# First keys one sequence at a time on two engines, other operation pairs on GpSimd, a fourth weights buffer and a new written order

**Profiler page.** The page is one execution under the profiler, slowest core; times in us unless marked ns, Lnnn a source line. Parts: engine busy times, 40 slices in busy tenths (PEclk is TensorE's granted clock), DMA queues, the critical chain, the costliest instruction groups (busy, mean ns, idle before and its releaser), DMA issues.

```text
span 270.3 us, 6215 instructions
## 1 busy us (share of the span) xinstructions
PE 248.2 (92%) x2061; PEld 178.3 (66%) x2061; DVE 193.5 (72%) x497; ACT 161.9 (60%) x648; POOL 119.5 (44%) x182
## 2 busy tenths in 40 slices
PE   8699989999999999989897878899999999999990
PEld 3345557645675777656574635677689888889880
DVE  1959999998998999999999999937686421101122
ACT  3478889889998768876723351248555637813210
POOL 0128344182338496354839988446247030000306
PEclk9979999999999999999999999999999999999996
DMA  6991000000000006100000000000000000000001
GB/s 161 397 329 34 0 4 4 0 2 1 5 0 2 1 2 242 72 2 1 0 2 4 0 2 1 2 1 2 0 2 0 21 2 0 0 0 2 19 0 40
DMA packets 4237, 9.22 MB, mean 34 GB/s; under 512 B 711, under 2 KB 2542, under 8 KB 4078
## 3 DMA queue, kind: packets, MB, share of 16 engines
q1 hardware_dynamic: 4206, 8.83, 9.4%
HBM read 8.30 MB, written 0.52 MB: 33 GB/s over the span
## 4 chain that ended last, share of the span: by engine, by line
PE 71%; DVE 15%; ACT 5%; issue 5%; POOL 3%; POOLq 0%; DVEq 0%
PE ps L1138 19%; PE ps L952 9%; PE ps L943 7%; PE ps L1130 5%; PE ps L962 5%; ACT probs L569 3%; PE ps L930 3%; PE ps L931 2%; DVE nmax L669 2%; PE ps L996 2%; POOL X L537 2%; PE ps L927 2%; PE ps L1148 2%; DVE weightsT L691 2%; DVE bd L730 2%
## 5 line engine op out<-in xcount | busy, mean ns | idle before, releaser
L569 ACT ACTIVATE probs<-ps,nmax 128x128 f32<-128x128 f32 x256 | 90.0, 387 | 9.3 <-DVE nmax L669 7.8
L569 ACT ACTIVATION_READ_ACCUMULATOR probs<-ps,nmax 128x1 f32 x256 | 58.0, 226 | 0.0
L1138 PE MATMUL ps<-hid,wh 128*128 128x256 f32 x256 | 56.9, 380 | 0.0
L1138 PEld LDWEIGHTS ps<-hid,wh 128*128 128x128 f32 x256 | 48.2, 190 | 7.1 <-issue 0.8
L530 POOL TENSOR_TENSOR rstd<-vpe,mhalf 128x2 f32<-128x2 f32 x24 | 17.1, 714 | 80.0 <-DVE vpe L790 79.8
L669 DVE TENSOR_REDUCE nmax<-ps 128x4 f32<-128x512 f32 x64 | 41.7, 679 | 3.9 <-PE ps L943 3.7
L537 POOL TENSOR_SCALAR X<-Z,mv,rstd 128x128 f32<-128x128 f32 x48 | 38.5, 810 | 2.1
L952 PE MATMUL ps<-ident,probs 128*128 128x128 f32 x256 | 36.4, 276 | 0.7 <-DVE outT L779 0.7
L952 PEld LDWEIGHTS ps<-ident,probs 128*128 128x128 f32 x256 | 29.1, 141 | 8.7 <-issue 2.7
L648 ACT ACTIVATE hid<-ps,cols 128x256 f32<-128x256 f32 x32 | 13.2, 472 | 25.7 <-PE ps L1138 25.6
L943 PE MATMUL ps<-bd,statT 32*128 32x512 f32 x192 | 27.4, 639 | 0.3 <-POOL bd L495 0.2
(11 more groups left out here) (132 smaller groups left out, 395.7 us busy)
## 6 DMA issues: line engine op xcount, KB each, us to landing
wh<-in_wh SPq DMA_DIRECT2D x1, 2048.0 KB, 8.9
rows<-in_rows SPq DMA_DIRECT2D x1, 576.0 KB, 5.6
wh<-in_xT SPq DMA_DIRECT2D x2, 256.0 KB, 3.7
X<-in_X SPq DMA_DIRECT2D x1, 512.0 KB, 6.1
ctxT<-in_ctxT SPq DMA_DIRECT2D x1, 512.0 KB, 6.9
wh<-in_maskI SPq DMA_DIRECT2D x1, 512.0 KB, 7.7
gT<-in_gT SPq DMA_DIRECT2D x1, 512.0 KB, 8.2
wi<-in_wi SPq DMA_DIRECT2D x1, 512.0 KB, 7.0
```

Source lines behind the costliest of these rows:

```text
L569: last = act.activation(probs[:, u % 3, S * h:S * (h + 1)], scores_ps(n, i)[:, S * h:S * (h + 1)], ACT.Exp, bias=nmax[:, u % (2 * GROUPS), ...
L1138: last = pe.matmul(bank[:, 2 * S * half:2 * S * (half + 1)], wh[:, layer - 1, c, o:o + 128], hid[layer - 1][:, j % 2, c, :], start=(c == 0 ...
```

**Starting point.**

| | us |
|---|---|
| median of 3 runs | 271.83 (271.77 to 272.28) |
| profiled execution | 272.12 |
| its span in the trace | 270.3 |

**Computes.**

```python
def layer0(x, ctx):                      # x: (8, 128, 128)
    x = layernorm(x + attention(x, x, causal))              # core A0: softmax attention
    x = layernorm(x + attention(x, ctx, mask) * fside)      # core A1: weights scaled by fside
    x = layernorm(x + experts_top2(x))                      # router, 8 low-rank experts
def layer1(x, ctx):
    x = layernorm(x + fsmn_memory(x @ W1 + b1) @ W2 + b2)   # by a Fourier transform over time
    x = layernorm(x + retention(x, ctx))                    # core RET: decay instead of softmax
    x = layernorm(x + ternary_ffn(x))                       # 128 -> 512 -> 512 -> 128, gated
```

**Patch.** Keys and queries of the first four sequences are projected in pieces: `firstK.b` (128 columns, one sequence) and `firstQ.j` (256 columns, two). VectorE writes the key blocks of sequences 0 and 2, ScalarE those of 1 and 3. The first half of the transposed input comes in two loads, so the first inputs are three. `probs` gets a fourth buffer. On GpSimd `bd` is written with multiply and multiply (the second by 1.0) instead of a single multiply, and `apply` with add and multiply, for which VectorE makes the negated mean. The lists of all engines are in a new order.

```diff
+PROBS = 4
+FIRST = 4
...
     "PE": (
-        "projK.0.0 projQ0.0 M.0.0 M.0.1 M.0.2 M.0.3 S.0 projV.0.0 M.1.0 M.1.1 T.0.0 projK.0.1 projQ0.1 M.1.2 T.0.1 "
...
+        "firstK.0 firstQ.0 M.0.0 firstK.1 M.0.1 firstK.2 M.0.2 M.0.3 S.0 M.1.0 projV.0.0 projK.0.1 M.1.1 projQ0 T.0.0 "
+        "projK.1.0 M.1.2 M.1.3 S.1 T.0.1 T.0.2 M.2.0 M.2.1 T.0.3 T.1.0 firstQ.1 T.1.1 M.2.2 firstK.3 M.2.3 S.2 T.1.2 "
...
     "ACT": (
-        "projQ0.0 exp.0.0 exp.0.1 exp.0.2 projQ0.1 projK.0.1 exp.0.3 exp.1.0 exp.1.1 exp.1.2 rT.0 exp.1.3 exp.2.0 "
...
+        "firstQ.0 firstK.1 exp.0.0 exp.0.1 projK.0.1 exp.0.2 projQ0 exp.0.3 projK.1.0 exp.1.0 exp.1.1 exp.1.2 "
+        "firstQ.1 firstK.3 exp.1.3 exp.2.0 rT.0 exp.2.1 exp.2.2 exp.2.3 rT.1 exp.3.0 exp.3.1 exp.3.2 rT.2 exp.3.3 "
...
     "DVE": (
-        "projK.0.0 max.0.0 max.0.1 projV.0.0 max.0.2 max.0.3 copy.0.0 masks copy.0.1 max.1.0 max.1.1 projV.1.0 "
...
+        "firstK.0 firstK.2 max.0.0 max.0.1 max.0.2 projV.0.0 max.0.3 copy.0.0 masks max.1.0 max.1.1 copy.0.1 copy.0.2 "
...
     "POOL": (
...
-        "apply.4.3 rstd.5.1 apply.5.1 rstd.5.2 apply.5.2 rstd.5.3 apply.5.3"
...
+        "rstd.5.1 apply.5.0 apply.5.1 rstd.5.2 apply.5.2 rstd.5.3 apply.5.3"
...
-        probs = sb("probs", [128, 3, HG * S])
+        probs = sb("probs", [128, PROBS, HG * S])
...
-            sp.dma_start(xT0[:, 0:512], t["xT0"][:, 0:512]).then_inc(first["xT0"], 16)
+            sp.dma_start(xT0[:, 0:256], t["xT0"][:, 0:256]).then_inc(first["xT0a"], 16)
             load("cols", "bfc")
+            sp.dma_start(xT0[:, 256:512], t["xT0"][:, 256:512]).then_inc(first["xT0b"], 16)
...
                 for i in range(HG):
                     last = pool.tensor_scalar(bd[:, 2 * j:2 * j + 2, i, :], pair(src, j).rearrange("p (b s) -> p b s", b=2),
-                                              col("head", i), None, ALU.mult)
+                                              col("head", i), 1.0, ALU.mult, ALU.mult)
...
-                        last = pool.tensor_scalar(X[:, b, :], Z[:, b, :], mv[:, m, b, 0:1], rstd[:, m, b:b + 1], ALU.subtract, ALU.mult)
+                        last = pool.tensor_scalar(X[:, b, :], Z[:, b, :], nmean[:, m, b:b + 1], rstd[:, m, b:b + 1], ALU.add, ALU.mult)
...
-                if u >= 3:
-                    wait_misc(act, ("T", SOFT[(u - 3) // GROUPS], (u - 3) % GROUPS))
+                if u >= PROBS:
+                    wait_misc(act, ("T", SOFT[(u - PROBS) // GROUPS], (u - PROBS) % GROUPS))
...
+                elif kind == "firstK":
+                    b, = arg
+                    bank = ready(op)
+                    act.wait_ge(consts, 1)
+                    for i in range(HG):
+                        last = act.activation(bd[:, b, i, :], bank[:, 0:S], ACT.Identity, bias=bkh[:, i:i + 1], scale=col("head", i))
+                    last.then_inc(first_keys[1], 1)
+                elif kind == "firstQ":
+                    j, = arg
+                    bank = ready(op)
+                    act.wait_ge(consts, 1)
+                    act.activation(pair(statT[:, 0, :], j), bank[:, 0:2 * S], ACT.Identity, bias=bqs[:, 0:1],
+                                   scale=SCALE).then_inc(first_queries, 1)
...
             dve.wait_ge(ld["cols"], 16)
+            dve.tensor_scalar(bkh[:, :], cols[:, COLS["head"]:COLS["head"] + HG], col("bk0"), None, ALU.mult)
...
-                elif kind == "projK":
-
-                    bank = ready(op)
-                    for b, n in ((0, 1), (1, 1), (2, 2)):
-                        for i in range(HG):
-                            last = dve.tensor_scalar(bd[:, b:b + n, i, :], bank[:, S * b:S * (b + n)].rearrange("p (b s) -> p b s", b=n),
-                                                     col("bk0"), col("head", i), ALU.add, ALU.mult)
-                        last.then_inc(bd_ready[b // 2], 1)
+                elif kind == "firstK":
+                    b, = arg
+                    bank = ready(op)
+                    for i in range(HG):
+                        last = dve.tensor_scalar(bd[:, b, i, :], bank[:, 0:S], col("bk0"), col("head", i), ALU.add, ALU.mult)
+                    last.then_inc(first_keys[0], 1)
...
                     dve.wait_ge(stats_ready, stats_of(n, j))
+                    dve.tensor_scalar(nmean[:, m, 2 * j:2 * j + 2], mv[:, m, 2 * j:2 * j + 2, 0], -1.0, None, ALU.mult)
...
             def quad_scores(n):
 
                 core, b = QUADS[n]
-                pe.wait_ge(bd_ready[b // 2], bd_value(core, b))
-                pe.wait_ge(statT_ready[core], b // 4 + 1 if core != A1 else b // 2 + 1)
+                if core == A0 and b < FIRST:
+                    pe.wait_ge(first_keys[b % 2], b // 2 + 1)
+                    pe.wait_ge(first_queries, b // 2 + 1)
+                else:
+                    pe.wait_ge(bd_ready[b // 2], bd_value(core, b))
+                    pe.wait_ge(statT_ready[core], {A0: 1, A1: b // 2 + 1, RET: b // 4 + 1}[core])
```

More of the change, by code:

```diff
@@ L150, in make_programs @@
             for engine, line in ORDER.items()}
-MISC_USES = dict(T=1, PV=1, rT=1, y=1, xT=1, projQ1=1, projK=1, projV=1, projK4=2, projQ0=1, route=1, gatedT=1, experts=1, foldV=1,
+MISC_USES = dict(T=1, PV=1, rT=1, y=1, xT=1, projQ1=1, firstK=1, firstQ=1, projK=1, projV=1, projK4=2, projQ0=1, route=1, gatedT=1, experts=1, foldV=1,
                  projP=1, memY=1, projQ4=2, silu=1, spread=1, retY=1, ffY=1, dft=1, idft=1, freqW=1, ff=1)
@@ L213, in build @@
         mv = sb("mv", [128, 5, B, 2])
+        nmean = sb("nmean", [128, 5, B])
         vpe = sb("vpe", [128, 5, B])
@@ L272, in build @@
         bqs = sb("bqs", [128, 2])
+        bkh = sb("bkh", [128, HG])
         ident = sb("ident", [128, 128])
@@ L282, in build @@
         ld = {name: sem(f"loaded_{name}") for name in t if name != "out"}
-        first = {name: sem(f"loaded_first_{name}") for name in ("w0", "xT0")}
+        first = {name: sem(f"loaded_first_{name}") for name in ("w0", "xT0a", "xT0b")}
         warm_ready = sem("warm_ready")
@@ L301, in build @@
         q4_cos, q4_sin = sem("q4_cos"), sem("q4_sin")
+        first_queries = sem("first_queries")
+        first_keys = [sem("first_keys_even"), sem("first_keys_odd")]
         bd_ready = [sem(f"bd_ready{j}") for j in range(PAIRS)]
@@ L378, in bd_value @@
         def bd_value(core, b):
-            if b >= 2:
-                return core + 1
-            return b + 1 if core == A0 else core + 2
+            return core + 1 if b >= FIRST else core
         def stat_no(n, j):
@@ L422, in taken @@
             kind, arg = op[0], op[1:]
+            if kind == "firstK":
+                return first_keys[arg[0] % 2], arg[0] // 2 + 1
+            if kind == "firstQ":
+                return first_queries, arg[0] + 1
+            if kind == "projQ0":
+                return statT_ready[0], 1
             if kind == "projK":
-                return (bd_ready[1], 1) if arg == (0, 0) else (kT_ready[arg[0]], arg[1] + 1 if arg[0] else 1)
+                return kT_ready[arg[0]], arg[1] + 1 if arg[0] else 1
             if kind == "ff":
@@ L443, in taken @@
                 return (q4_cos, q4_sin)[k], arg[0] + 1
-            one = dict(projQ0=statT_ready[0], projQ1=statT_ready[1], route=routed, gatedT=gatedT_ready, projP=p_ready,
+            one = dict(projQ1=statT_ready[1], route=routed, gatedT=gatedT_ready, projP=p_ready,
                        silu=silu_ready, spread=sd_ready, freqW=wfreq_ready, foldV=wvc_ready, dft=prod_ready, idft=mem_ready,
@@ L472, in _ @@
             sp.wait_ge(vals_ready[0], 2)
-            sp.wait_ge(statT_ready[0], 2)
+            sp.wait_ge(first_queries, FIRST // 2)
+            sp.wait_ge(statT_ready[0], 1)
             load("wh")
@@ L565, in exps @@
                 act.wait_ge(negmax, u + 1)
-                if u >= 3:
-                    wait_misc(act, ("T", SOFT[(u - 3) // GROUPS], (u - 3) % GROUPS))
+                if u >= PROBS:
+                    wait_misc(act, ("T", SOFT[(u - PROBS) // GROUPS], (u - PROBS) % GROUPS))
                 for h in range(HG):
-                    last = act.activation(probs[:, u % 3, S * h:S * (h + 1)], scores_ps(n, i)[:, S * h:S * (h + 1)], ACT.Exp,
+                    p = probs[:, u % PROBS, S * h:S * (h + 1)]
+                    last = act.activation(p, scores_ps(n, i)[:, S * h:S * (h + 1)], ACT.Exp,
                                           bias=nmax[:, u % (2 * GROUPS), h:h + 1],
@@ L584, in _ @@
                                    bias=col("bk0" if c == 0 else "bk1")).then_inc(kT_ready[c], 1)
-                elif kind == "projQ0":
-                    h, = arg
+                elif kind == "firstK":
+                    b, = arg
                     bank = ready(op)
                     act.wait_ge(consts, 1)
-                    act.activation(statT[:, 0, 512 * h:512 * (h + 1)], bank, ACT.Identity, bias=bqs[:, 0:1],
+                    for i in range(HG):
[7 more added lines that the diff above has]
```

(26 more changed lines are left out.)

**Effect.** Faster: a run takes 0.58% less time than it did.

| | before | after |
|---|---|---|
| median, same chip, 6 runs each | 271.75 us (271.43 to 272.28) | 270.15 us (269.29 to 270.24) |
| profiled execution, and its span | 272.12, 270.3 us | 270.19, 268.4 us |
| on a second chip, 25 and 12 runs | 271.71 us | 270.95 us |

The ratio is 0.9942 with a 95% interval of 0.9914 to 0.997 on the first chip and 0.9977 (0.9949 to 1.0005) on the second. So the change is faster by 0.6% on the first chip, little more than a third of the 1.6% that was forecast, and by 0.2% on the second, where the interval includes no change. The times of both kernels lie in groups that go with the mean granted clock of the run. On the two chips of the experiments 18 of 54 runs of before had a clock of 0.992 or more and took 269.43 to 270.52 us; the other 36 had 0.990 or less and took 271.14 to 272.20 us.

A forecast was written before the change was run, and what follows sets the result against it. The prediction took TensorE and VectorE together to bound the kernel, with VectorE pacing from 120 to 180 us. It summed 271.8 - 1.7 (head) - 1.3 (tail) - 1.3 (middle) = 267.5 us, with 264.2 to 270.8 us holding it 8 times in 10.

The forecast's parts named there:

- the head: Start of the kernel: first exponential near 8.3 us, 3 us earlier, about 1.3 us given back at the mask; 1.7 us counted.
- the middle: Between layers: faster GpSimd normalisations and key blocks, fourth weights buffer; 1.3 us of 8.5 us TensorE gaps recovered, least certain.
- The tail: Last chain on GpSimd: add and multiply about 450 ns instead of 810, negated means give back 0.1 us; 1.3 us counted.
- The way to the other side: GpSimd pairs no faster, new order makes VectorE wait for loads and banks: 272.8 us; chance of slower 0.07.

**Why the forecast was right in direction and wrong in size.**

The forecast was 267.5 us: 1.7 us from an earlier first exponential, 1.3 us from a shorter tail on GpSimd, 1.3 us from fewer TensorE gaps in the middle.

**The main cause of the measured gain is the TensorE clock at 12 to 18 us; what the change saves elsewhere it loses again.** In the profile before TensorE waits 2.08 us for the first exponentials at 10.7 to 12.8 us, and the granted clock then falls to the 1.2 GHz level: 0.50 from 14 to 16 us, 1.00 in the profile after. Four matmuls take 3.52 us there, against 1.88 us at the upper level. The kernel before with nothing but five matmuls in that wait, whose results nobody reads, took 270.30 us, 0.9961 (0.9938 to 0.9984) of before: 1.4 us, where the whole change brought 1.6 us on one chip and 0.8 us on another. Its second sequence came 1.76 us earlier, and the span was 1.7 us shorter. In the changed order the wait at that place is short: TensorE is busy for 1.64 of the 2 us from 10 to 12 us, before for 0.69. The forecast held nothing of this, so what it got of the gain from here is luck.

That the fall costs this time and that filling the wait removes it is shown: all 12 runs with the filled wait had a clock of 0.992 or more, of before only 7 of 25 on that chip. The wait alone does not bring the fall, though. The old order with only the new operation pairs on GpSimd waited 2.46 us at the same place in its profile, and the clock stayed at 1.00. Its first four matmuls had taken 1.88 us, while before they took 3.19. In the kernel with the filled wait they took 3.06 us, and the clock did not fall. So in these single traces the fall stands only where slow first matmuls and an unfilled wait of 2 us come together; that both are needed is not shown, nor why an execution starts slowly.

The Trainium skill, in TensorE: Matmul & The Clock Gate, section HAM oscillation, says that a wait inside a matmul kernel can bring the clock down to the half level, so that the next matmuls start slowly. The trace agrees in kind: the fall stands behind a wait, and filling the wait removed it. The page's own case waits for DMA; this one waits for ScalarE.

**At an even clock the change is worth about nothing.** Before, in its 18 runs with a clock of 0.992 or more, took 269.43 to 270.52 us, twelve of them 269.67 or less. After, in its 10 runs of 0.993 or more, took 269.26 to 270.24 us. This compares runs grouped by their clock over several chips, so it bounds the worth to some tenths of a microsecond and no closer. The traces show where the parts go (us; start of VectorE's operation, and the end of the span):

| | before | wait filled | new pairs alone | changed kernel |
|---|---|---|---|---|
| first row maximum, third sequence | 25.79 | 24.04 | 23.09 | 23.05 |
| last row maximum | 131.1 | 129.4 | 129.4 | 129.9 |
| scaling of the last but one group of outputs | 261.40 | 259.74 | 259.33 | 260.59 |
| end of the span | 270.3 | 268.6 | 267.1 | 268.4 |

Against the kernel with the filled wait the changed kernel is 1.0 us ahead at the third sequence, 0.85 us behind at the scaling, and wins 1.05 us after it: 0.2 us in all. The clock is the other 1.7 us between the two spans. Two of the three terms of the forecast failed, the head and the middle.

**The head, forecast at 3 us, of which 1.7 carried: this step failed.** The row of before, 4.45 us of key blocks in front of the first row maximum, was read rightly, and the first exponential did come earlier: 9.65 us instead of 11.22 (8.3 was forecast). The eight narrower operations took 2.7 us, as forecast, but between them VectorE waited 1.14 us for the projection of the third sequence's keys, which the forecast put at nothing. And it was taken for granted that an earlier first exponential moves what follows. With the split projections alone it came at 8.98 us, and the kernel took 271.48 us, 1.0011 of before. In that kernel VectorE stood for 2.54 us at the integer mask, which, in the profiles where VectorE waited for it, landed at 13.8 to 14.8 us. I had priced that wait at 1.3 us and the remainder as gain; in the changed kernel's two profiles it was 0.24 and 1.70 us. The pairs-only kernel, with the old head, quick first matmuls and no fall, began the second sequence's row maximum at 16.40 us and the third's at 23.09; the changed kernel began them at 16.19 and 23.05. Against that kernel nothing of the head was left by the third sequence. Against the kernel with the filled wait, whose first matmuls were slow, 1.0 us was left; so judging by these two the term is worth 0 to 1.0 us at this point and not 1.7.

**The tail, forecast at 1.3 us, was right.** The normalisation of one tile fell from 810 to 474 ns, against 450 assumed. In the tail the two tiles of each of the last two groups take 0.88 us together instead of 1.57, and GpSimd no longer holds up the last reciprocal root. From the start of VectorE's scaling of the last but one group to the end of the span the time went from 8.9 us (261.40 to 270.3) to 7.8 us (260.59 to 268.4). With the wait filled in both, the pairs made the old order 1.18 us faster (270.30 to 269.12 us).

**The middle, forecast as a gain of 1.3 us, went the other way, and this is the largest error.** Between the third sequence and the scaling of the last but one group the changed kernel loses 1.8 us against the kernel with the filled wait and 1.3 us against the old order with the pairs alone. From 120 to 180 us TensorE had 8.5 us of gaps before and 10.4 us after. Faster GpSimd operations do not close gaps by themselves: in the old order with the pairs and the filled wait TensorE is busy 51.2 of these 60 us, before 51.5. The new order, on the other hand, puts the transposes right behind GpSimd, and TensorE waits 4.0 us for normalised tiles, before 1.2. With the old pairs in the new order the same wait grew to 10.3 us and the kernel took 283.29 us. So the pairs are worth 12 to 13 us in the new order, some of it by a lower clock (0.94 from 150 to 180 us), and 1.2 us in the old one. Old order, pairs and a filled wait took 269.12 us, the changed kernel 270.95 us on that chip. That the new order alone makes this difference is not shown: the changed kernel in the old order, on another chip, took 270.28 us, as much as in the new one within the noise. There the split first projections and the fourth weights buffer are what is left to cost it the 1.2 us; the buffer was never tried by itself.

**The way to the other side** that the forecast named, pairs that are no faster, was refuted by the profile after (474 ns instead of 810). That the new order makes an engine meet its inputs too soon was the half of it that came true.

**What was overlooked.** The granted clock of 0.91 for 12 to 30 us stood beside the busy times of that stretch, and the profile page's clock row shows a 7 in one early slice. Neither was read. No term of the sum held a clock, though it moved the span by 1.7 us, more than any gain that the change brought.

**What to carry to other kernels.**

Before pricing a change by durations, look for slices where the granted clock is below full and for the wait in front of them; if filling that wait with matmuls whose results nobody reads moves the time, this is the first baseline, and the rest is compared with it. An operation that starts earlier is worth at most the distance to the next fixed arrival, so follow the engine's list to its next load before counting the gain. An order that was written for quick operations can lose badly when they take longer (here 12 to 13 us, for 336 ns more on a tile and some 415 ns on a key block), so try new operations in the old order first.

**What the runs showed that was not expected.**

- GpSimd's time depends on the pair of operations and not only on the size: subtract and multiply on 128x128 took 810 ns, add and multiply 474; on 128x256 a single multiply by a column took 939 ns and the same followed by a multiply by 1.0 took 525, though it is one operation more.
- The clock column shows 1.00 from 4 to 6 us in the kernel before, yet its first four 128x512 matmuls took 3.19 us there, and 1.88 us in the profile of the kernel with the pairs alone. The first slow stretch shows in durations and not in the column. With the quick start the first row maximum came at 9.49 us instead of 10.51. Whether this start makes the difference between the runs at 269.6 and those at 270.3 us was not settled.
- The mean clock of a run does not rank runs by itself: before took 269.43 to 269.67 us at 0.992 and 0.993, but 270.30 to 270.52 us at 0.996. The mean counts the end of the span too, where TensorE has no work: from 262 to 266 us the granted clock was 0.67 in the kernel with the pairs alone, a 268.92 us run, and 0.99 in the one with the filled wait, a 270.46 us run.
- A delay of 1.76 us at the second of the 16 softmax quads reached the end of the kernel almost unchanged (1.7 us), through 250 us of work. An advance at the first one was lost by the third: with the split projections alone that began at 24.79 us, with the wait filled at 24.04.
